# A graph network on eight cores: halved norms, a search shared with ScalarE, and products split by GpSimd

## The diff under test

The first group's norms are computed in two halves, and ScalarE and VectorE split its first rows before they turn to later groups; TensorE's transposes run two steps ahead instead of three. ScalarE searches tile 0 alone, counting by the sum of signs; VectorE searches tile 1, then tile 2, and moves the bounds of tile 3 while ScalarE counts for it. ScalarE's splits of W_V and W_O move behind its search of tile 0. ScalarE copies the products of the weights once, in f32, and GpSimd makes both f16 parts. TensorE forms the products of W_V and W_O later, around and behind the degrees, the last of them behind the second layer's mixing, and `repair` comes first after the search.

```diff
...
-        AHEAD, LAG = 2, 3
+        AHEAD, LAG = 2, 2
+        BY_SIGNS = [0, T - 1]
+        SIGNS_MIDDLE = 2 * K_KEEP - 1 - N
+        NEAR, SIGN_SHIFT = 2 * STEPS, 2 * STEPS + 3
+        LADDER += [2 * step for step in LADDER] + [MIDDLE, MIDDLE - SIGNS_MIDDLE * LADDER[0] / 2, -LADDER[0] / 2]
...
-            product(2, 0, triangle=False)
-            product(2, 1, triangle=False, some=range(2))
+            product(2, 0, triangle=False, some=range(2))
             count_found()
-            product(2, 1, triangle=False, some=range(2, T))
+            product(2, 0, triangle=False, some=range(2, T))
             eng.wait_ge(prod_used, 2 * T)
             eng.wait_ge(adj_made, 2)
             xw(0, 0)
+            degrees()
             xw(0, 1)
-            product(2, 2, triangle=False, some=range(2))
-            degrees()
-            product(2, 2, triangle=False, some=range(2, T))
-            product(2, 3, triangle=False, some=range(1))
+            product(2, 1, triangle=False, some=range(2))
             spread_degrees()
-            product(2, 3, triangle=False, some=range(1, T))
+            product(2, 1, triangle=False, some=range(2, T))
+            product(2, 2, triangle=False)
+            spread_first((0, 1))
             xw(0, 2)
-            spread_first((0, 1))
             xw(0, 3)
             spread(0, 2)
...
+            product(2, 3, triangle=False)
...
-            for q in range(AHEAD):
-                for h in range(NH):
-                    square(q, h)
-                root(q)
+            square(0, 0)
+            square(0, 1)
+            root(0, SUMS[0])
+            square(1, 0)
+            root(0, SUMS[1])
+            split_hi(0, 0)
+            square(1, 1)
+            split_hi(0, 1)
+            root(1)
             for q in range(NGA):
...
-            split_w_hi(2, range(T))
-            split_w_hi(3, (0, 1))
...
+            def count_signs(t, at, k):
+                n = BY_SIGNS.index(t)
+                if k == 0:
+                    eng.wait_ge(near_set, n + 1)
+                    eng.wait_ge(s_diag, 2 * t + 2)
+                elif n == 0:
+                    eng.wait_ge(bound_moved, k)
+                else:
+                    eng.wait_ge(bound_set, k)
+                eng.activation(signs, work[:, t, :], ACT.Sign, bias=at, scale=-1.0,
+                               accum_out=above[:, t, k:k + 1]).then_inc(signs_summed, 1)
+            def bound_of(t, k):
+                if k == 0:
+                    return near[:, t, 0:1]
+                return bound[:, t, STEPS + 1:STEPS + 2] if k == STEPS else bound[:, t, k:k + 1]
+            def move_bound(t, k):
+                eng.wait_ge(signs_summed, k + 1)
+                new, step = bound[:, t, k + 1:k + 2], step_of[:, t, k:k + 1]
+                if k == 0:
+                    eng.activation(new, above[:, t, 0:1], ACT.Identity, bias=near[:, t, 1:2],
+                                   scale=step_of[:, t, NEAR + 2:NEAR + 3]).then_inc(bound_moved, 1)
+                else:
+                    eng.activation(move[:, t, k:k + 1], above[:, t, k:k + 1], ACT.Sign,
+                                   bias=ladder[:, SIGN_SHIFT:SIGN_SHIFT + 1], scale=-1.0).then_inc(move_chosen, 1)
+                    eng.wait_ge(move_chosen, k)
+                    end = eng.activation(new, move[:, t, k:k + 1], ACT.Identity, bias=bound[:, t, k:k + 1], scale=step)
+                    if k < STEPS - 1:
+                        end.then_inc(bound_moved, 1)
+                    else:
+                        end.then_inc(move_chosen, 1)
+                        eng.wait_ge(move_chosen, STEPS)
+                        eng.activation(bound[:, t, STEPS + 1:STEPS + 2], new, ACT.Identity,
+                                       bias=step).then_inc(bound_moved, 1)
...
-            deviation(1)
-            split_w_hi(3, (2, 3))
+            for k in range(STEPS):
+                count_signs(0, bound_of(0, k), k)
+                move_bound(0, k)
+                if k == 0:
+                    deviation(1)
+            count_signs(0, bound_of(0, STEPS), STEPS)
+            split_w_hi(2, range(T))
+            split_w_hi(3, range(T))
             copy_cross(2)
             copy_row(2)
             copy_mirrored(3)
+            deviation(2)
             copy_cross(3)
             copy_row(3)
...
+            def copy_product(k, d):
                 n = T * k + d
                 eng.wait_ge(prod_done, n + 1)
-                if T <= n < 2 * T:
-                    eng.wait_ge(prod_lo, n - T + 1)
-                src = PROD_BANK[n % PB] if n < 2 * T else M_BANK[d]
-                diagonal = slice(d * P, (d + 1) * P)
-                if dst is m_hi:
-                    eng.activation(dst[:, d, :], src[:, :], ACT.Copy, scale=scale).then_inc(mhi_done, 1)
-                else:
-                    r = slice((d + 1) * P, N)
-                    if d < T - 1:
-                        eng.activation(prod_f[:, n % T, r], src[:, r], ACT.Copy, scale=scale)
-                        eng.activation(dst[:, d, r], src[:, r], ACT.Copy, scale=scale)
-                    eng.activation(prod_f[:, n % T, diagonal], src[:, diagonal], ACT.Copy, scale=scale / 2)
-                    eng.activation(dst[:, d, diagonal], src[:, diagonal], ACT.Copy,
-                                   scale=scale / 2).then_inc(prod_used, 1)
+                src, r, diagonal = PROD_BANK[n % PB], slice((d + 1) * P, N), slice(d * P, (d + 1) * P)
+                if d < T - 1:
+                    eng.activation(prod_f[k][:, d, r], src[:, r], ACT.Copy, scale=P_SCALE)
+                eng.activation(prod_f[k][:, d, diagonal], src[:, diagonal], ACT.Copy,
+                               scale=P_SCALE / 2).then_inc(prod_used, 1)
...
-            deviation(2)
             deviation(3)
-            product_hi(0, 0, pg_hi, P_SCALE)
+            count_signs(3, bound_of(3, 0), 0)
             x_split(0, 2)
+            count_signs(3, bound_of(3, 1), 1)
+            copy_product(GRAV, 0)
+            count_signs(3, bound_of(3, 2), 2)
+            copy_product(GRAV, 1)
+            count_signs(3, bound_of(3, 3), 3)
+            copy_product(GRAV, 2)
+            count_signs(3, bound_of(3, 4), 4)
+            copy_product(GRAV, 3)
+            count_signs(3, bound_of(3, STEPS), STEPS)
             x_split(0, 3)
-            for d in range(1, T):
-                product_hi(0, d, pg_hi, P_SCALE)
             for d in range(T):
-                product_hi(1, d, pl_hi, P_SCALE)
-            for d in range(2):
-                product_hi(2, d, m_hi, M_SCALE)
-            xw_split(0, 0)
-            xw_split(0, 1)
+                copy_product(LANG, d)
             eng.wait_ge(dg_link, 1)
             eng.activation(dcol[:, 1, :], dcol[:, 0, :], ACT.Sqrt).then_inc(dg_sqrt, 1)
-            product_hi(2, 2, m_hi, M_SCALE)
+            product_hi(0)
+            xw_split(0, 0)
             eng.preload_act_table_set("natural_log_exp_and_others")
-            for t in range(T):
+            xw_split(0, 1)
+            def graph_high(t):
                 eng.wait_ge(anf_done, t + 1)
                 eng.activation(an_hi[:, t, :], an_f[:, t, :], ACT.Copy).then_inc(anhi_done, 1)
-            product_hi(2, 3, m_hi, M_SCALE)
+            graph_high(0)
+            graph_high(1)
+            product_hi(1)
+            graph_high(2)
+            graph_high(3)
+            product_hi(2)
...
+            for h in range(NH):
+                sum_squares(0, h)
+                for k in range(RS_LINKS):
+                    norm_step(0, k, SUMS[h])
+            sum_squares(1, 0)
+            split_lo(0, 0)
+            sum_squares(1, 1)
+            norm_step(1, 0)
...
+            def choose_by_signs(t, k):
+                eng.wait_ge(signs_summed, STEPS + 1 + k + 1)
+                op, by = (ALU.add, NEAR + 2) if k == 0 else (ALU.is_le, STEPS + k)
+                middle = SIGNS_MIDDLE if k == 0 else -SIGNS_MIDDLE
+                linked(t, eng.tensor_scalar(move[:, t, k:k + 1], above[:, t, k:k + 1], float(middle),
+                                            step_of[:, t, by:by + 1], op, ALU.mult))
             def take_move(t, k):
                 ready(t)
...
             eng.wait_ge(const_set, 6)
-            begin(0, 1)
+            spread_of(0)
+            guess(0)
+            spread_of(1)
+            guess(1)
             for k in range(STEPS):
-                narrow(0, 1, k)
-            finish(0, 1)
+                narrow(1, k)
+            upper_end(1)
+            part_below(0)
+            count_end(1)
+            part_below(1)
+            largest_below(0)
+            largest_below(1)
+            rank(0)
+            rank(1)
+            pick_out(0)
+            pick_out(1)
             keep(0)
             keep(1)
             add_kept(1)
-            begin(2, 3)
-            for k in range(STEPS):
-                narrow(2, 3, k)
-            finish(2, 3)
+            spread_of(2)
+            guess(2)
```

(205 more changed lines are left out.)

51 lines of the change are left out of this document (24 added, 27 removed).

## What the kernel has to compute

```python
# layer 0: graph from all of x
xn = transpose(x, (2, 0, 1))                       # 512 x 64 x 128
x_norm = xn / maximum(norm(xn, axis=-1, keepdims=True), 1e-12)
mean_sim = einsum('nbl,mbl->nm', x_norm, x_norm) / B
# keep in each row the k = int(512 * 0.3) = 153 largest entries other than the diagonal
A = where(mask, mean_sim, 0); deg = A.sum(axis=0)
An = dinv[:, None] * A * dinv[None, :]             # dinv = rsqrt(deg) where deg > 0
x = layernorm(x + (einsum over An of (xn @ adj)) + bias0)
# layers 1 and 2: x = layernorm(x + x mixed by (adj * adj) + bias)
# layer 3: z_l, z_g, v = h @ W_lang.T, h @ W_grav.T, h @ W_V.T; cosine and gaussian kernels
#          of 128 x 128, masked by adj, made row-stochastic; out = (K @ v) @ W_O.T
x = layernorm(x + layer3(x))
```

## Where the time went without the edit

| | before |
|---|---|
| time, median of 3 | 320.34 us (319.83 to 321.27) |
| profiled execution, span of the slowest core | 320.0 us (cores 310.3 to 320.0) |
| busy: PE, DVE, ACT, POOL | 272.5, 249.0, 154.1, 147.7 us |
| PE busy from 20 to 111 us | 90.30 of 91 us |
| PE busy from 119 to 144, 144 to 150, 150 to 170 us | 24.27 of 25, 6.00 of 6, 17.83 of 20 us |
| PE clock granted from 119 to 144 us | 0.83 |
| PE busy from 200 to 310 us | 93.33 of 110 us |
| PE's wait ahead of the count of found rows (L554) | 2.2 us, ended by DVE |
| degrees (L579) on the chain | 175.63 us |

### Its profile

One profiled execution on the slowest core, in us unless ns is written; L12 is line 12 of the kernel. 1 busy time (PEld: TensorE's weight loads), 2 busy tenths in 40 slices (PEclk: granted clock), 3 DMA queues, 4 the chain that ended last, 5 costly groups with the idle time before them and its releaser, 6 DMA issues.

```text
span 320.0 us, 5678 instructions; the slowest of 8 cores (310.3 to 320.0 us)
## 1 busy us (share of the span) xinstructions
PE 272.5 (85%) x2076; PEld 181.7 (57%) x2076; DVE 249.0 (78%) x612; ACT 154.1 (48%) x311; POOL 147.7 (46%) x193
## 2 busy tenths in 40 slices
PE   0369999999999969999997999782897997899980
PEld 0247777777767749998655555221445473466430
DVE  0898899899999402995998878998789658657984
ACT  2575776766766642102642754433532444222263
POOL 2467777877757945701903497712050112000521
PEclk9979999999999996999997999996799998999996
DMA  6978646546444040006000000000000000000033
GB/s 155 342 226 308 227 134 203 193 142 219 165 133 133 0 131 3 3 8 256 2 2 3 0 2 0 0 2 0 1 0 3 0 2 0 0 2 0 3 121 141
DMA packets 7580, 26.13 MB, mean 82 GB/s; under 512 B 896, under 2 KB 1024, under 8 KB 5632
## 3 DMA queue, kind: packets, MB, share of 16 engines
q1 hardware_dynamic: 7552, 25.76, 24.2%
HBM read 23.66 MB, written 2.10 MB: 80 GB/s over the span
## 4 chain that ended last, share of the span: by engine, by line
PE 51%; DVE 32%; ACT 7%; DMA 5%; issue 3%; POOL 1%; SPq 0%; DVEq 0%; ACTq 0%
PE bank L489 9%; PE bank L481 7%; PE bank L491 5%; PE bank L468 5%; PE bank L494 5%; PE bank L470 5%; PE bank L469 5%; PE bank L492 4%; DVE ss L1211 4%; DVE arena L1627 3%; DMA o_sb<-x_turned 3%; DVE stats L1562 3%; DMA y_f<-W_O_turned 2%; DVE ws_hi L1305 2%; DVE arena L1240 2%
## 5 line engine op out<-in xcount | busy, mean ns | idle before, releaser
L489 PE MATMUL bank<-arena 128*128 128x512 f16 (+3 forms) x256 | 72.1, 307 | 3.5 <-DVE arena L1240 3.5
L491 PE MATMUL bank<-arena 128*128 128x384 f16 (+1 forms) x192 | 53.9, 281 | 0.0
L494 PE MATMUL bank<-arena 128*128 128x384 f16 (+1 forms) x192 | 53.8, 280 | 0.0
L481 PE MATMUL bank<-ident,y_f 128*128 128x128 f32 x256 | 40.2, 283 | 13.4 <-POOL y_f L1908 13.4
L492 PE MATMUL bank<-arena 128*128 128x128 f16 x256 | 50.8, 224 | 0.0
L897 ACT ACTIVATE arena<-bank 128x512 f16<-128x512 f32 x64 | 37.7, 593 | 25.6 <-PE bank L481 25.5
L1211 DVE TENSOR_REDUCE ss<-t_sb 128x8 f32<-128x1024 f32 x32 | 38.7, 1214 | 14.0 <-ACT t_sb L886 14.0
L1240 DVE TENSOR_TENSOR arena<-bank,arena 128x512 f16<-128x512 f32 x64 | 42.4, 680 | 5.0 <-ACT arena L897 5.0
L481 PEld LDWEIGHTS bank<-ident,y_f 128*128 128x128 f32 x256 | 31.3, 147 | 14.2 <-issue 13.4
L468 PE MATMUL bank<-arena 128*128 128x512 f16 (+1 forms) x100 | 31.9, 335 | 2.2 <-DVE arena L1619 0.9
L492 PEld LDWEIGHTS bank<-arena 128*128 128x128 f16 x256 | 25.7, 101 | 13.3 <-issue 0.4
(11 more groups left out here) (274 smaller groups left out, 674.7 us busy)
## 6 DMA issues: line engine op xcount, KB each, us to landing
o_sb<-x_turned SPq DMA_DIRECT2D x3, 1024.0 KB, 9.6
t<-x_turned SPq DMA_DIRECT2D x3, 1024.0 KB, 6.2
wg_both<-x_turned SPq DMA_DIRECT2D x3, 1024.0 KB, 5.6
wl_both<-x_turned SPq DMA_DIRECT2D x3, 1024.0 KB, 6.1
h_sb<-x_turned SPq DMA_DIRECT2D x3, 1024.0 KB, 5.6
arena<-x_own SPq DMA_DIRECT2D x2, 1024.0 KB, 6.4
h_sb<-x_turned SPq DMA_DIRECT2D x2, 512.0 KB, 6.8
o_sb<-L_gnn_W_grav SPq DMA_DIRECT2D x1, 1024.0 KB, 5.9
```

Of the source, the lines that this page charges most:

```text
L481: last = eng.transpose(XT_BANK[n % len(XT_BANK)][:, c], xn_f[:, b, c], ident[:, :])
L489: last = eng.matmul(S_BANK[t][:, r], hi[:, c], hi[:, r], start=first, stop=False)
L491: eng.matmul(S_BANK[t][:, off], hi[:, c], lo[:, off], start=False, stop=False)
L494: last = eng.matmul(S_BANK[t][:, off], lo[:, c], hi[:, off], start=False, stop=False)
```

## Measured

The edit cost 4.9% of the run time.

The changed kernel takes 335.53 us against 320.08 us for the kernel before, run beside it: a ratio of 1.0489, 95% interval 1.0433 to 1.0545. It is slower by about 15 us, where 9 us faster were forecast. In some executions the cores of one die show a lower granted clock and take longer; the ratios here leave such executions out, and the medians contain at most one of them, which moves them by 0.3 us at most.

The account below looks back on a forecast made before the run. Bounds: the pipeline's filling, the turn from similarity to neighbour search, and the search with the weights' products behind it. Terms: 2.5 + 4.5 + 4 - 2 = 9 us faster, 311 us, range 305 to 317.

Parts of the forecast that it names:

- The halved norms: Filling of the pipeline: GpSimd starts normalising about 1.2 us earlier and ScalarE splits before squaring the next groups; 2.5 us won.
- The turn from the stream to the search: ScalarE's W_O split moves behind the search: 3 us, up to 3 more if the clock stays up; counted 4.5.
- The search: Paired search of tile 2 shrinks to rounds beside ScalarE, and TensorE has less work ahead of the degrees; counted 4 us.
- give-back: Ahead of the first sum: GpSimd's LANG split precedes the biased rows; the last product is done later; counted 2 us lost.
- The rival named in the forecast: Tile 3's rounds hold up copies freeing TensorE's banks, ScalarE reloads tables: some 12 us lost, about 323 us; slower 0.03.

## Looking back

### Why the prediction was wrong

**The main cause: the lead of TensorE's transposes went from three rows to two.** The change makes it 2 beside everything else, and the forecast passed over it. It reasoned that TensorE was busy for 90.3 of 91 us of the stream, so that whatever was won at the start would stay won. That is the step that failed: full TensorE was the outcome of a lead of three, not a property of the work. With two, a group of four rows takes 7.2 us instead of 5.88, on every core, and the stream ends at 134.4 us instead of 115.3. The number changed alone in the kernel before took it from 319.59 to 336.74 us. In the changed kernel with the first group's norms whole it is worth 16.7 us (333.74 against 317.04 us).

**How it costs that.** Each row is split into two f16 parts: ScalarE writes the high part, VectorE subtracts it from the row and so makes the low part. VectorE's program placed a row's low part behind a sum of squares of a later group, which waits for ScalarE's squares, and these stand behind the same row's high part. At a lead of two TensorE needs that low part before it may transpose the row three places on, which closes a loop of 5.4 us over three of four rows. With only the low parts of a group's third and fourth rows moved ahead of the sums, and the lead still two, the kernel took 316.52 us, 19.0 us less than the changed kernel, at 5.88 us a group. The page "PSUM — Partial Sum Buffer" of the Trainium skill (Engine vs sequencer instructions) says that the queues of ScalarE, VectorE and GpSimd are strictly first in, first out. The trace agrees: the low part began at 70.28 us, where the sum ahead of it ended, though its high part was done at 67.98.

**The halved norms, forecast to give 2.5 us.** The norms of the first group of rows are computed in two halves, so that its first rows go ahead sooner. They do bring the first similarity matmul from 19.89 to 16.39 us, but nothing of it reaches the second group: its square root runs on ScalarE at 17.40 us instead of 15.31, and its first similarity matmul is later, not earlier. Before and after:

```profile
27.43 0.38 PE L489 MATMUL bank<-arena 128*128 128x512 f16 x1
```

```profile
31.14 0.38 PE L511 MATMUL bank<-arena 128*128 128x512 f16 x1
```

At a lead of two the stream ends on average 2.3 us later with halves than with whole norms (133.5 and 131.2 us), though the whole times differ by only 0.5% in their ratios (1.0489 and 1.0434), whose intervals overlap. With a lead of three, halves gave 326.03 us and whole norms 317.04: they cost 9.0 us. On three cores, at 5.88 us a group, the stream ends 2.1 us later than with whole norms (117.6 against 115.5 on average). Five settle at 6.55 us a group and end it 7.9 us later (123.4), and the slowest core is what counts.

**The turn from the stream to the search, forecast at 4.5 us: right on average, but not everywhere.** ScalarE no longer splits W_O, after a wait for its load, ahead of what TensorE needs to close the first rows. From the end of the stream to the closing of the last row it was 29.6 to 35.0 us on the eight cores (mean 32.0), and is 28.0 us on all: 4.0 us. The forecast read the slowest core, where it is 7.1 us: there TensorE was idle for 3.2 us and its clock was granted at 0.50 from 119.7 to 126 us, and neither happens now.

**The search, forecast at 4 us, and its give-back, forecast at 2: the gain was right, the give-back far too small, and it lies elsewhere.** These are means of the eight profiled cores, the kernel before against the changed one with lead and norms as before. From the closing of the last row to the degrees it was 25.1 us and is 20.8: 4.3 us won. From the degrees to the first sum it was 10.5 and is 15.1: 4.6 us lost. Behind the first sum it was 131.9 and is 134.5: 2.6 us lost. So 7.2 us are given back where 2 were forecast. Ahead of the sum, TensorE must now do what it did ahead of the degrees (in the changed kernel it is busy for 13.56 of 14.8 us), and VectorE waits 4.16 us for the third row of x times adj, which TensorE forms only behind the first spread, and makes its low part before it starts the sum. That this holds the sum is read from the trace and was not tried alone. The forecast had put the give-back on GpSimd's LANG split ahead of the sum. Moved out of the way, at a lead of three, that split let the sum come no earlier (15.5 to 16.6 us behind the degrees instead of 15.1), but gave 2.2 us behind it, 1.84 of them in two small steps of VectorE that took 0.16 us each instead of 1.08. The last product of W_V and W_O, which the change also moved behind the first sum, was not tried alone. All of it, the turn included, is worth 2.6 us: with lead and norms as before, the changed kernel took 317.04 us against 319.59.

**The rival named in the forecast** was that rounds of the fourth tile hold up the copies that free TensorE's banks, and that tables are reloaded between functions, for some 12 us. The first half happened, on a small scale: in the changed kernel TensorE waits 2.9 us in two pieces for ScalarE's copies (L1046), which stand between its counting rounds.

```profile
170.32 0.22 PE L490 MATMUL bank<-wg_both 128*128 128x128 f16 x1 [2.46 <-ACT arena L1046]
```

TensorE then adds up the count of found rows at 180.78 us, 2.6 us after VectorE had it ready (178.18); before, TensorE had to wait 2.2 us for it. The second half did not happen: no table is loaded in the search, only the one ahead of the exponentials, 1.28 us, as before.

### What to carry to other kernels

When an engine is full, ask which depth of lookahead keeps it full before counting on it: take one row's way round the engines, each step with what stands ahead of it in that engine's program, and see how many rows of lead it spans. Lookahead and the order in the other engines' programs are one choice; here a lead of three with the old order and two with the low parts first both gave 5.88 us a group, two with the old order 7.2. An earlier start of a pipeline is worth nothing unless the second group comes earlier too and the steady rhythm behind it is the same, and on eight cores it must be the same on every one. Read a gain on all cores as well: what the slowest one of a single execution shows may be its clock, as the turn's 7.1 us against 4.0 on average.

### What the runs showed of the hardware

A pipeline of engines can have two stable rhythms under one program. With the lead at three and the halved start, three cores ran the stream at 5.88 us a group up to their last three groups, and five ran at 6.55 from the fifth group on. The kernel before changes from 5.88 to 6.55 for its last three groups, on all eight cores. In the long rhythm GpSimd's multiplications fall on VectorE's small steps: a 128x16 product of two tiles took 0.72 us instead of 0.17 and ended at 63.70, with GpSimd's multiplication (62.62 to 63.66); a maximum with a constant took 0.90 instead of 0.17 and ended at 62.18, with the multiplication before that one (to 62.16). So VectorE showed 79.00 of 80 us busy and yet did 135 instructions where a core in the short rhythm did 147. On the five cores the long rhythm lasted to the end of the stream. Why a start falls into one or the other was not found.

The page "SBUF — State Buffer" of the Trainium skill (SBUF: two separate sides) says that VectorE and GpSimd share a pair of ports under an exclusive lock, held for a whole instruction, when VectorE runs in a two-port mode, or when it reads two SBUF inputs and GpSimd's operation reads SBUF too. The ends of those two steps agree with that. So do the two 128x4 steps behind the first sum: 1.08 us each under three 128x512 operations of GpSimd (189.34 to 193.24 us), the second ending at 193.26, and 0.16 each in the run with the LANG split early, where they began at 193.22, after GpSimd's three (189.26 to 193.17). No run here took GpSimd's multiplications away.
